# Attention with running statistics: K/V projection groups emitted behind the score statistics instead of ahead of them

### What does this kernel compute?

```python
kv = x @ W.T
K, V = kv[..., :d], kv[..., d:]
scores = einsum('bqd,bkd->bqk', x, K) + causal_mask
a = x + einsum('bqk,bkd->bqd', softmax(scores), V)
x = layernorm(x + a)
h = silu(x @ w1.T * s1) * (x @ w2.T * s2)
h = gelu(h @ h1.T * sh1)
h = gelu(h @ h2.T * sh2)
x = layernorm(x + h @ w3.T * s3)
```

### What was edited?

In a job that is not the last of its block, the K/V groups of the next block are emitted behind the statistics of job n and behind the scores of job n+1, just ahead of the transposes. In the last job of a block they stay where they were, since the scores of the next job need them.

```diff
     for n in range(NJOBS):
         j, t = jobq[n]
+        last = (n + 1 == n_end[j])
+        k0 = k1 = 0
         if j + 1 < nblk:
             p = len(_parts(j))
             k0 = (n - n_start[j]) * 16 // p
             k1 = (n - n_start[j] + 1) * 16 // p
-            if k1 > k0:
-                kv_prod_groups(j + 1, k0, k1)
+        if last and k1 > k0:
+            kv_prod_groups(j + 1, k0, k1)
         emit_stats_exp(n)
         try_emit_S()
+        if (not last) and k1 > k0:
+            kv_prod_groups(j + 1, k0, k1)
         emit_T(n)
         emit_PV(n)
```

### What did one profiled run look like?

How to read it: one execution, slowest core, us unless ns; L and a number is a source line. 1 busy time by engine, 2 the same in 40 slices (tenths; PEclk the granted TensorE clock), 3 DMA queues, 4 the chain that set the end, 5 groups by cost and what they waited for, 6 DMA issues and landing times.

```text
span 6068.1 us, 60543 instructions; the slowest of 8 cores (6039.2 to 6068.1 us)
## 1 busy us (share of the span) xinstructions
PE 4982.7 (82%) x23056; PEld 2237.1 (37%) x23056; DVE 1586.1 (26%) x3008; ACT 604.1 (10%) x1368; POOL 225.9 (4%) x207
## 2 busy tenths in 40 slices
PE   4777777777777777777887298999999799999997
PEld 3432233233333333333333143444444344444443
DVE  2333333344444444444444420000000320000002
ACT  0001000000000000000000121000000210000001
POOL 0000000000000000000000010000000010000000
PEclk8888888888889999999999599999999899999998
DMA  5000000001000101111111156666565466666562
GB/s 76 1 8 8 8 8 8 8 9 15 8 8 9 15 10 15 16 16 16 20 21 16 14 70 73 80 73 80 72 82 70 74 79 72 81 71 82 70 83 56
DMA packets 404443, 243.61 MB, mean 40 GB/s; under 512 B 4672, under 2 KB 397888, under 8 KB 404160
## 3 DMA queue, kind: packets, MB, share of 16 engines
q0 software_dynamic: 400560, 230.70, 31.6%
q10 hardware_dynamic: 2304, 8.39, 0.3%
q1 hardware_dynamic: 1296, 0.66, 0.1%
HBM read 457.84 MB, written 8.39 MB: 77 GB/s over the span
## 4 chain that ended last, share of the span: by engine, by line
PE 70%; DVE 15%; issue 6%; ACT 6%; DMA 1%; another core or an unknown queue 1%; DVEq 1%; ACTq 0%; POOL 0%; POOLq 0%
PE S L107 20%; PE KVA L107 18%; PE KVB L107 18%; PE PVp L107 12%; ACT P L442 4%; DVE bmax_sb L423 3%; DVE PT L111 2%; DVE V L111 2%; PE TPp L461 2%; DVE K L111 2%; DVE O_sb L493 2%; DVE nm_sb L433 1%; DVE d_sb L428 1%; DMA ar<-h1T 1%
## 5 line engine op out<-in xcount | busy, mean ns | idle before, releaser
L107 PE MATMUL PVp<-V,PT 128*128 128x512 bf16 x2208 | 752.1, 501 | 245.8 <-DVE PT L111 245.8
L493 DVE SCALAR_TENSOR_TENSOR O_sb<-O_sb,ct_sb,PVp 128x512 f32<-128x512 f32 x544 | 406.4, 747 | 887.7 <-PE PVp L107 858.0
L107 PE MATMUL S<-hA,ar 128*128 128x512 bf16 x2560 | 562.9, 381 | 34.3 <-DMA ar<-h1T 32.3
L107 PE MATMUL S<-K,x_fm 128*128 128x512 bf16 (+1 forms) x2304 | 523.6, 370 | 49.4 <-DVE V L111 49.4
L700 DVE TENSOR_SCALAR hB<-S,s_sb 128x512 bf16<-128x512 f32 x16 | 12.0, 751 | 1907.5 <-PE S L107 1907.5
L461 PE MATMUL TPp<-idn_sb,P 128*128 128x128 bf16 x1088 | 104.4, 218 | 443.7 <-ACT P L442 443.7
L107 PEld LDWEIGHTS PVp<-V,PT 128*128 128x128 bf16 x2208 | 238.1, 116 | 600.5 <-issue 499.6
L107 PE MATMUL S<-hB,ar 128*128 128x512 bf16 x2048 | 447.2, 379 | 2.0 <-ACT hB L670 2.0
L107 PEld LDWEIGHTS S<-hA,ar 128*128 128x128 bf16 x2560 | 251.2, 98 | 340.1 <-issue 41.2
L107 PEld LDWEIGHTS S<-K,x_fm 128*128 128x128 bf16 x2304 | 218.0, 98 | 321.0 <-issue 71.7
L438 ACT ACTIVATE ct_sb<-d_sb 128x1 f32<-128x1 f32 x272 | 55.1, 203 | 2726.0 <-DVE nm_sb L433 2726.0
(11 more groups left out here) (101 smaller groups left out, 3824.4 us busy)
## 6 DMA issues: line engine op xcount, KB each, us to landing
ar<-h1T POOLq DMA_DIRECT2D x32, 2048.0 KB, 22.3
ar<-h2T POOLq DMA_DIRECT2D x32, 2048.0 KB, 21.3
xk<-xT POOLq DMA_DIRECT2D x32, 1024.0 KB, 12.2
ar<-w1T POOLq DMA_DIRECT2D x32, 512.0 KB, 6.5
ar<-w2T POOLq DMA_DIRECT2D x32, 512.0 KB, 8.7
ar<-w3T POOLq DMA_DIRECT2D x8, 2048.0 KB, 15.0
out<-outst ACTq DMA_DIRECT2D x16, 512.0 KB, 2.6
x_fm<-xqT POOLq DMA_DIRECT2D x1, 4096.0 KB, 33.5
```

Of the source, the lines that this page charges most:

```text
L107: (lambda e: e.matmul(P_, L_, R_, start=st_, stop=sp_)))(
L493: (lambda O_, C_, Pp: (lambda e: e.scalar_tensor_tensor(O_, O_, C_, Pp, ALU.mult, ALU.add)))(O_sb[:, t, h * 512:(h + 1) * 512], ct_sb[:, q ...
```

### How fast was the old version?

| what | value |
| --- | --- |
| time, median of 2 runs | 6498.35 us (6369.18 to 6627.52) |
| profiled execution, its own time | 6069.89 us |
| profiled execution, span of its slowest core (core 2) | 6068.1 us |
| spans of the eight cores | 6039.2 to 6068.1 us |
| TensorE busy (matmul) | 4982.7 us, 82% |
| VectorE busy | 1586.1 us, 26% |
| ScalarE busy | 604.1 us, 10% |
| TensorE's mean granted clock, by core | 0.922 to 0.926 of full speed |

### Faster or slower?

Change in run time: -5.2%.

The changed kernel is faster: the ratio of its time to that of the kernel before is 0.948, with a 95% interval of 0.9448 to 0.9512. The medians over all executions are 6284.23 us (5774.63 to 6448.96, 11 runs) after and 6472.84 us (6084.45 to 6795.3, 10 runs) before; the ratio leaves out executions in which the cores of one die ran at a lower clock than the others, and so compares 5774.63 to 5779.66 us after with the three fastest before, 6084.45, 6085.08 and 6113.15 us. The profiled execution after has a span of 5771.9 us, 296 us under the one before.

A forecast was written before the change was run, and what follows sets the result against it. The prediction took TensorE's waits on the chain through VectorE to bound the attention stage. Of 135 us for the order it kept 115, added 20 to 30 us for the clock, and forecast 6360 us, range 6170 to 6480.

The forecast's parts named there:

- That chain runs through VectorE: Attention jobs: K/V evacuation stands ahead of the maximum on VectorE; transposes wait for the exponential, 443.7 us over 272 jobs.
- The gains by job: Moved attention jobs: 0.2 us gained in 142 with one K/V group, 1.0 in 70 with two, 1.3 in 28 with more.
- Its 0.69 us pushes the PT copy: One-group jobs: evacuation after the sum update moves the PT copy from 0.56 to about 1.1 us behind the transposes' start.
- The sum of 135 us for the order: Attention stage: gains of the 240 moved jobs, 142 x 0.2 + 70 x 1.0 + 28 x 1.3 us.
- At half the clock ... a part of the jobs gains nothing: Attention jobs: at half clock TensorE already hides the chain; granted clock 0.85 in an early stretch.
- I keep 115 us: Attention stage: the 135 us sum cut to 115 us for jobs that gain nothing at a low clock.
- shorter idle may lift the clock a little: 20 to 30 us more: TensorE's clock: less idle time may raise it slightly, adding 20 to 30 us of gain.
- The way to the other side: Attention: clock stays low, each of 240 moved jobs pays 0.55 us copy delay, 130 us, giving 6630 us; slower: chance 0.07.
- The feed-forward part unchanged: Feed-forward stages: claimed not to change.

### Why was the prediction right about the chain and wrong about the clock?

The forecast was 2.1% faster (6360 for 6498 us); measured was 5.2% (ratio 0.948, 0.9448 to 0.9512). The direction and the chain it named were right. What it took the clock to do was wrong, and the clock's term of the sum was too small by a factor of five.

**The main cause.** In the kernel before, the row maximum stood behind the K/V evacuations in VectorE's list, and the chain from the maximum over the exponential to the transposes made TensorE wait 443.7 us. With the statistics ahead of the evacuations this wait is 130.0 us. The wait for the PT copy grew by 151 us and 11 us of waits for banks were added, so TensorE idles 151 us less in the attention blocks (314 - 151 - 11, rounded). Because the idle stretches became shorter, TensorE also ran at its higher clock for more of the time (granted clock 0.94 for 0.91), and the same matmuls were busy for 136 us less; that the clock follows the waits is shown below by filling them. The two together are the 287 us by which the blocks are shorter.

**"That chain runs through VectorE" (the transposes wait because the maximum stands behind an evacuation): right.** With VectorE's new order alone, and TensorE's list as before, the ratio was 0.9633 and the wait for the exponential 134.2 us. With TensorE's new order alone the wait grew to 910.4 us and the kernel took 6840.0 us. The lever is VectorE's order; TensorE's order adds that a third K/V group of a job need not stall for its bank (10.9 us of such waits instead of 65.5).

**The gains by job, 0.2 us with one K/V group, 1.0 with two, 1.3 with more: about right at the full clock.** From one second product to the next, a job with one group takes 8.52 us before (337.26 to 345.78) and 8.29 after (643.42 to 651.71); one with two takes 10.25 us (2307.82 to 2318.07) and 9.09 (2021.14 to 2030.23). One with five, taken before from the run whose waits were filled, takes 15.43 us (2837.01 to 2852.44) and 14.64 after (2808.51 to 2823.15): 0.8 and not 1.3, among other things since its third group waits 0.37 us for its bank, which the prediction left out.

**"Its 0.69 us pushes the PT copy" back: right.** The copy starts 1.14 us behind the transposes (forecast 1.1) instead of 0.56, and the wait of the second product for it went from 234.9 to 386.0 us. This takes back about half of what the shorter wait for the exponential gives.

**The sum of 135 us for the order: right.** With extra matmuls in the waits, which bring both kernels to a clock of 1.00, the attention blocks last 2727 us with the old order and 2580 us with the new, 147 us less. Some 15 of these come from the extra matmuls of the old order in the last jobs of the blocks; the 240 moved jobs give 132 us.

**"At half the clock ... a part of the jobs gains nothing", "I keep 115 us", and "shorter idle may lift the clock a little: 20 to 30 us more": the step that failed.** The clock was taken as a given level that hides part of the gain, with a small bonus for which no row was named. But no chain was hidden by a low clock: in the job with one group that the prediction read, the granted clock before was 1.00 from the K/V group to the transposes (1510.4 to 1515.9 us) and 0.51 on the second product behind the two waits (1517.2 to 1520.5 us). That product was slow in 139 of the 142 jobs with one group before and in 88 after, and from one second product to the next these jobs took 110 us less in sum (1366.6 to 1257.0 us for 141 of them), where 142 x 0.2 = 28 us was forecast. Instead of the 115 us that were kept for the order, TensorE's idle time fell by 151 us. The clock follows the waits that the change shortens, and its term measured 136 us instead of 20 to 30, as TensorE's busy time has it; taken as what is left of the 287 us when the 132 us of the order at the full clock are taken off, it is 155 us. The proof is the kernel before with six needless matmuls put into each job's wait: nothing in its chain is shorter, TensorE does 1632 matmuls more, and it ran at 0.9582 of the time before (0.9554 to 0.961), with the clock in the attention blocks at 1.00 instead of 0.91 and the second product's mean at 379 ns instead of 501. The rows for this lay in the profile before: a second product that took 3.57 us, behind waits of 1.73 and 0.86 us, next to one of 1.89, and a mean of 501 ns in a group whose full-clock mean is 379. The busy time of that group was 738.5 us before and 514.8 with the waits filled, so the group alone had 224 us to give, and the change took 114 of them (624.3 us after); the scores, which now follow the second product, gave some back (mean 398 ns after, 379 before), and the K/V groups gained too (380 ns for 395).

**The way to the other side**, a delayed copy in every job with nothing gained at a low clock, did not come about: the copy was delayed as feared (the wait for it grew from 0.86 to 1.44 us), but the clock rose from 0.91 to 0.94.

**The feed-forward part unchanged: right**, 2588 us before and 2582 after.

### What carries over to other kernels?

In a list that an engine works strictly in order, put the link of the dependency chain that another engine waits for ahead of work that has slack, and count where the displaced work lands: here it delayed the next link by 0.6 us per job. When a change takes waits out of a stage in which TensorE's granted clock is under 1, put the clock into the sum as a term of its own: compare the mean of a group of matmuls with the mean of the same shape at the full clock, and the difference times the count is a first estimate of what is at stake (here (501 - 379) ns x 2176 = 265 us, where filling the waits took 224 us off that group's busy time). A cheap test of that term is to fill the wait with needless matmuls and see whether the kernel becomes faster. The fill must fit into the wait: where only 0.56 us was idle, six matmuls made the job 0.58 us longer.

### What did the runs show of the hardware?

In the attention blocks TensorE's granted clock moved between 2.4 GHz and half of that, in some jobs and not in others, at waits that were each short: 1.73 us ahead of the transposes and 0.86 us ahead of a second product that took 3.57 us, or 0.91 and 1.44 us ahead of one that took 3.00 us. The granted clock was 1.00 ahead of the product that took 3.57 us, and 0.51 during it. With 0.44 and 0.86 us, or with one wait of 1.44 us alone in the jobs with one group, the clock of the stage was 1.00. Over the six kernels it falls as the waits for the exponential, the copy and the banks add up: 1.00 at 352 and at 425 us in all, 0.94 at 527, 0.93 at 566, 0.91 at 679 and 0.82 at 1145. Which single job is slow, its own waits do not tell: behind mostly 1.7 and 0.9 us it was 139 of 142 jobs with one K/V group, but 4 of 70 with two.

The Trainium skill, page "TensorE: Matmul & The Clock Gate", section "A second HAM failure mode: psum-queue depth-cycling", tells of a kernel whose many small idle times between groups of matmuls make the clock swing between its two levels, while the typical matmul still shows its full-clock 379 ns. The changed kernel's trace agrees: its second product has a median of 379 ns and a mean of 440. In the kernel before, that group's median is off the full clock too (487 ns, mean 501), and only the other groups lie near 379.

Needless work can pay: 1632 matmuls more, about 350 us of TensorE time at 1.72 us for eight, made the blocks 252 us shorter, since most of them ran while TensorE would have waited for the chain, and the products on the chain ran at the full clock.
